# Graph layer and mixture of experts on one core: the weights' low halves and the start of the edge count are put in another order

### Which function is being tuned?

```python
deg = max(segment_sum(ones, dst), 1)
xl = layernorm(x)
h = xl @ W_self.T + (segment_sum(xl[src], dst) / deg) @ W_neigh.T + bias
x = x + layernorm(h) * gamma + beta
xl = layernorm(x)
x = x + shared_experts(xl) + routed_experts(xl, top 6 of 64, capacity 234)
```

### What does the change do?

The weights' rounding on ScalarE moves ahead of the square root of the row statistics. GpSimd subtracts for the first weight; VectorE subtracts for the second inside the loop, behind groups 3 and 4 (the fourth and fifth). ScalarE's one-hot work waits for the table of edges and no longer for the table of windows. The places of group 0 are set before the window table is finished, and the four register loads stand between the row statistics. Three small operations on token validity move behind the loop. At the end the parts (8, 9) and (9, 10) become one, and two pairs of semaphores are merged into single ones that count.

```diff
-JOINS = ((0, 2), (2, 4), (4, 6), (6, 8), (8, 9), (9, 10))
+JOINS = ((0, 2), (2, 4), (4, 6), (6, 8), (8, 10))
...
 # GpSimd, behind its constants
+            for c in range(0, DC, 2):
+                pool.wait_ge(s_sh, c // 2 + 1)
+                g.tensor_tensor(out=flat(ws_lo[:, c:c + 2, :]), in0=flat(ws[:, c:c + 2, :]),
+                                in1=flat(ws_hi[:, c:c + 2, :]).bitcast(F32), op=ALU.subtract).then_inc(s_sl, 1)
...
 # TensorE, half_project
-                        pe.wait_ge(s_sl, DC)
+                        pe.wait_ge(s_sl, DC // 2)
...
+                elif k == 2:
+                    pe.wait_ge(s_snl, DC // 2)
...
-            pe.wait_ge(s_win, 1)
             for g in range(NG):
...
 # ScalarE
-            act.wait_ge(s_win, 1)
+            act.wait_ge(s_edge, 1)
             act.wait_ge(s_cst, 3)
             distance(0)
             for g in range(3):
                 distance(g + 1)
                 low_hot(g)
+            def gnn_high(k):
+                act.wait_ge((s_w, s_wn)[k], 16)
+                for c in range(0, DC, 2):
+                    A.activation(flat((ws_hi, wn_hi)[k][:, c:c + 2, :]), flat((ws, wn)[k][:, c:c + 2, :]), ACT.Copy
+                                 ).then_inc(s_sh, 1)
+
+            gnn_high(0)
+            gnn_high(1)
             act.wait_ge(s_var, 1)
             A.activation(sd[:, :], ve[:, :], ACT.Sqrt).then_inc(s_sqrt, 1)
             act.wait_ge(s_ln, 1)
             normalise(0)
-            for k, (a, b) in enumerate(((ws, ws_hi), (wn, wn_hi))):
-                act.wait_ge((s_w, s_wn)[k], 16)
-                for c in range(0, DC, 2):
-                    A.activation(flat(b[:, c:c + 2, :]), flat(a[:, c:c + 2, :]), ACT.Copy).then_inc(s_sh, 1)
...
 # VectorE; the table of windows is finished between places(0, ...) and places(1, ...)
-            first = [first_node(n) for n in range(4)]
-            for g in range(2):
-                for b in range(2):
-                    places(g, b)
...
+            for b in range(2):
+                places(0, b)
...
+            V.tensor_copy(wtab[:, :, :], wtab_f[:, :, :]).then_inc(s_win, 1)
+            for b in range(2):
+                places(1, b)
+            first = []
             dve.wait_ge(s_x, 32)
             for w in range(NT):
                 own.mark(V.bn_stats(stat[:, w, :], xs[:, w, :]))
+                if w == 1:
+                    dve.wait_ge(s_win, 1)
+                if 1 <= w < 5:
+                    first.append(first_node(w - 1))
...
             for g in range(2):
                 for b in range(2):
                     add_half(g, b)
                     next_places(g + 2, b)
-            for k, (a, hi_, lo_) in enumerate(((ws, ws_hi, ws_lo), (wn, wn_hi, wn_lo))):
-                for c in range(0, DC, 2):
-                    dve.wait_ge(s_sh, 2 * k + c // 2 + 1)
-                    V.tensor_tensor(flat(lo_[:, c:c + 2, :]), flat(a[:, c:c + 2, :]), flat(hi_[:, c:c + 2, :]).bitcast(F32),
-                                    ALU.subtract).then_inc(s_sl, 1)
...
                 next_places(g + 2, 1)
+                if g in (3, 4):
+                    c = 2 * (g - 3)
+                    dve.wait_ge(s_sh, 3 + g - 3)
+                    V.tensor_tensor(flat(wn_lo[:, c:c + 2, :]), flat(wn[:, c:c + 2, :]), flat(wn_hi[:, c:c + 2, :]).bitcast(F32),
+                                    ALU.subtract).then_inc(s_snl, 1)
...
 # VectorE, the last adds
                     add_even(2)
+                    add_odd(9)
                     add_even(4)
-                    add_odd(9)
-                    add_even(5)
```

More of the change, by code:

```diff
@@ L336, in gnn_moe @@
         s_win = sem("windows_known")
+        s_snl = sem("w_neigh_low")
+        s_edge, s_at = sem("edges_in_rows"), sem("places_known_of_edges")
         s_w0, s_w0b = sem("windows_begin"), sem("windows_spread")
@@ L396, in gnn_moe @@
         s_pick, s_put, s_fa = sem("last_rows_picked"), sem("last_y_spread"), sem("odd_sums_added")
-        e_yh = sem("last_y_high"), sem("last_second_y_high")
-        e_yl = sem("last_y_low"), sem("last_second_y_low")
+        e_yh, e_yl = sem("last_y_high"), sem("last_y_low")
         s_odd, s_even, s_oi = sem("odd_sums_final"), sem("even_sums_final"), sem("odd_sums_in")
@@ L471, in _ @@
                 else:
-                    sp.wait_ge(s_join[0], (1, 0, 2, 0, 3, 4)[k])
+                    sp.wait_ge(s_join[0], (1, 0, 2, 0, 3)[k])
                 sp.dma_start(rows_of[0][:, a:b, :], even_sb[:, a:b, :]).then_inc(s_all, 16)
@@ L479, in _, with flat @@
             g = nc.gpsimd
+            def flat(a):
+                return a.rearrange("p a n -> p (a n)")
             g.memset(zero_f[:, :], 0.0).then_inc(s_zc, 1)
@@ L628, in count_more @@
             def count_more():
+                pe.wait_ge(s_win, 1)
                 total = pe.value_load(wtab[0:1, 3, NW - 1:NW], min_val=0, max_val=MORE * NW)
@@ L877, in spread_both @@
                     spread(w, 0, True, False)
-                pe.wait_ge(e_yh[1], 1)
-                pe.wait_ge(e_yl[1], 1)
+                pe.wait_ge(e_yh, 2)
+                pe.wait_ge(e_yl, 2)
                 for w in range(NT):
@@ L920, in expert_body @@
                     pe.wait_ge(s_pick, 2)
-                    pe.wait_ge(e_yh[0], 1)
-                    pe.wait_ge(e_yl[0], 1)
+                    pe.wait_ge(e_yh, 1)
+                    pe.wait_ge(e_yl, 1)
                     with pe.If(r[2 * U - 1] > r[2 * U - 2]):
@@ L1186, in y_high @@
                 A.activation(flat(xt[0][h][0][:, :, :]), ps[:, 4 * h + 3, :], ACT.Copy, scale=kept[h][U - 1][:, :]
-                             ).then_inc(e_yh[h], 1)
+                             ).then_inc(e_yh, 1)
             def y_both(e, s, more, r0, r1):
@@ L1286, in _, with ends_of @@
             dve.wait_ge(s_eT, 1)
[L1287 to L1293, removed]
+            def ends_of(j, op):
+                return V.tensor_reduce(wrow[0:1, j, :], ps[0:1, 7, j * ET:(j + 1) * ET].rearrange("p (g t) -> p g t", t=WT),
+                                       AX.X, op)
@@ L1294, in _ @@
+            ends_of(0, ALU.min).then_inc(s_w0, 1)
+            own.mark(ends_of(1, ALU.max))
             dve.wait_ge(s_w0, 1)
+            own.mark(V.tensor_copy(wtab_f[:, 0, :], wrow[:, 0, :]))
             own.wait()
-            own.mark(V.tensor_copy(wtab_f[:, 0, :], wrow[:, 0, :]))
             own.mark(V.tensor_tensor(wrow[:, 1, :], wrow[:, 1, :], wrow[:, 0, :], ALU.subtract))
             dve.wait_ge(s_eT, 2)
-            own.mark(V.tensor_copy(edge[:, :], ps[0:EP, 6, 0:3 * ET]))
+            V.tensor_copy(edge[:, :], ps[0:EP, 6, 0:3 * ET]).then_inc(s_edge, 1)
@@ L1301, in _ @@
             own.wait()
             own.mark(V.tensor_scalar(wint[:, :], wrow[:, 1, :], 1639.0, None, ALU.mult))
+            dve.wait_ge(s_edge, 1)
             dve.wait_ge(s_w0b, 1)
[L1304 to L1307, removed]
+            V.tensor_tensor(away[:, :].rearrange("p (g t) -> p g t", t=WT),
+                            edge[:, 2 * ET:3 * ET].rearrange("p (g t) -> p g t", t=WT),
+                            ps[0:EP, 5, 0:NW].rearrange("p (g a) -> p g a", a=1).broadcast_to([EP, NW, WT]),
+                            ALU.subtract).then_inc(s_at, 1)
@@ L1308, in _ @@
             own.wait()
             own.mark(V.tensor_single_scalar(wint[:, :], wint[:, :], 16, ALU.arith_shift_right))
-            own.mark(V.tensor_tensor(place_f[:, :], away[:, :], edge[:, ET:2 * ET], ALU.add))
+            dve.wait_ge(s_at, 1)
+            V.tensor_tensor(place_f[:, :], away[:, :], edge[:, ET:2 * ET], ALU.add).then_inc(s_at, 1)
+            dve.wait_ge(s_at, 2)
+            V.scalar_tensor_tensor(out=place_f[:, :], in0=away[:, :], scalar=float(WIN), in1=place_f[:, :],
+                                   op0=ALU.is_lt, op1=ALU.mult).then_inc(s_at, 1)
@@ L1311, in _ @@
             own.wait()
-            own.mark(V.scalar_tensor_tensor(out=place_f[:, :], in0=away[:, :], scalar=float(WIN), in1=place_f[:, :],
-                                            op0=ALU.is_lt, op1=ALU.mult))
             own.mark(V.tensor_copy(wtab_f[:, 1, :], wint[:, :]))
[L1315 to L1323, removed]
             def places(g, b):
@@ L1387, in keep_self @@
                 dve.wait_ge(s_self, w + 1)
+                if w == 0:
+                    dve.wait_ge(s_vec, 48)
                 V.tensor_tensor(flat(t_t[:, bass.ds(w, 1), :]), ps[:, 5, :], bias_b[:, :], ALU.add).then_inc(s_selfc, 1)
@@ L1403, in z_low @@
                                 ALU.subtract).then_inc(s_zl, 1)
-            first = [first_node(n) for n in range(4)]
-            for g in range(2):
-                for b in range(2):
-                    places(g, b)
+            dve.wait_ge(s_cst, 3)
+            dve.wait_ge(s_at, 3)
+            for b in range(2):
+                places(0, b)
+            own.wait()
+            dve.wait_ge(s_cst, 13)
```

(17 more changed lines are left out.)

### Where does the old version spend its time?

The page is one execution under the profiler, slowest core; times in us unless marked ns, Lnnn a source line. Parts: engine busy times, 40 slices in busy tenths (PEclk is TensorE's granted clock), DMA queues, the critical chain, the costliest instruction groups (busy, mean ns, idle before and its releaser), DMA issues.

```text
span 791.5 us, 15436 instructions
## 1 busy us (share of the span) xinstructions
PE 732.7 (93%) x3599; PEld 583.1 (74%) x3600; DVE 634.4 (80%) x1392; ACT 562.4 (71%) x988; POOL 296.5 (37%) x206
## 2 busy tenths in 40 slices
PE   2499998899999999899999999999999989999994
PEld 1266666777777777687888888887888868888873
DVE  6999997688879885679888766888766796777966
ACT  7888873566645665679878866988766786778940
POOL 2000000000000002248667765856765565775622
PEclk9599999999999999999999999999999999999998
DMA  8000009211118002579999998999988997998758
GB/s 299 2 1 1 2 15 225 80 53 64 70 62 338 27 27 82 197 226 332 337 342 320 309 296 251 265 306 341 335 273 241 276 352 249 290 305 264 216 146 290
DMA packets 57539, 160.46 MB, mean 203 GB/s; under 512 B 12984, under 2 KB 13112, under 8 KB 56848
## 3 DMA queue, kind: packets, MB, share of 16 engines
q1 hardware_dynamic: 36096, 125.80, 44.0%
q0 software_dynamic: 21392, 34.10, 19.2%
HBM read 144.02 MB, written 34.57 MB: 226 GB/s over the span
## 4 chain that ended last, share of the span: by engine, by line
PE 57%; issue 18%; DVE 11%; DMA 8%; ACT 4%; ACTq 1%; POOL 1%; POOLq 0%; DVEq 0%; SPq 0%
PE ps L838 39%; PE ps L658 10%; DMA xs<-beta 4%; PE ps L831 3%; DVE w_lo L1712 2%; DMA xn<-t_rows,tokidx 2%; PE ps L851 2%; DVE st L1483 1%; DMA out<-t_t,tokidx 1%; ACT w_hi L1155 1%; PE ps L706 1%; DMA wbufs<-out 1%; PE ps L646 1%; DVE xs L1510 1%; DVE zone L1507 1%
## 5 line engine op out<-in xcount | busy, mean ns | idle before, releaser
L525 POOL DMA_INDIRECT xn<-t_rows,tokidx x91 | 120.4, 1323 | 250.7 <-DVE tokidx L1653 194.8
L1712 DVE TENSOR_TENSOR w_lo<-wbufs,w_hi 128x1024 fp32r<-128x1024 f32 x128 | 155.9, 1218 | 4.9 <-ACT w_hi L1155 3.4
L838 PE MATMUL ps<-w_hi,xt_hi 128*128 128x512 f32 x364 | 148.3, 407 | 3.5 <-DVE w_lo L1712 2.8
L838 PE MATMUL ps<-w_hi,xt_lo 128*128 128x512 f32 x364 | 142.3, 391 | 0.0
L838 PE MATMUL ps<-w_lo,xt_hi 128*128 128x512 f32 x364 | 142.0, 390 | 0.0
L1155 ACT ACTIVATE w_hi<-wbufs 128x1024 fp32r<-128x1024 f32 x128 | 129.4, 1072 | 3.6 <-PE ps L658 1.7
L529 POOL DMA_INDIRECT out<-t_t,tokidx x49 | 92.1, 1879 | 64.7 <-ACT t_t L1179 41.6
L529 POOL DMA_INDIRECT odd_sums<-t_t,tokidx x40 | 72.5, 1813 | 52.5 <-issue 29.9
L1731 DVE TENSOR_TENSOR hh<-ps,sil 128x256 f32<-128x256 f32 x91 | 38.5, 424 | 65.4 <-ACT sil L1168 64.6
L1168 ACT ACTIVATE sil<-ps 128x256 f32<-128x256 f32 x91 | 34.9, 384 | 71.1 <-PE ps L838 71.0
L838 PEld LDWEIGHTS ps<-w_hi,xt_hi 128*128 128x128 f32 x364 | 68.4, 188 | 20.2 <-DVE w_lo L1712 5.1
(11 more groups left out here) (258 smaller groups left out, 1614.5 us busy)
## 6 DMA issues: line engine op xcount, KB each, us to landing
wbufs<-expert_w SPq DMA_DIRECT2D x64, 1536.0 KB, 10.8
xs<-beta POOLq DMA_DIRECT2D x1, 2560.0 KB, 28.7
t_rows<-zone SPq DMA_DIRECT2D x10, 256.0 KB, 2.0
out<-xs SPq DMA_DIRECT2D x10, 256.0 KB, 2.5
odd_sums<-xs SPq DMA_DIRECT2D x10, 256.0 KB, 2.0
wbufs<-odd_sums SPq DMA_DIRECT2D x1, 2560.0 KB, 9.6
xs<-x SPq DMA_DIRECT2D x1, 2304.0 KB
zone<-shared_gu SPq DMA_DIRECT2D x1, 2048.0 KB, 11.7
```

The costliest lines, as they stand in the source:

```text
L525: g.indirect_dma_start(gx[h][e % U], None, t_dram, listed(e, h), bounds_check=N - 1, oob_is_err=False).then_inc(done, 16)
L838: m = T.matmul(ps[:, bank, :], a[i][:, c, :], b[j][:, c * D:(c + 1) * D], start=(c == 0 and p == 0), stop=(c == chunks - 1 and p == 2))
L1712: V.tensor_tensor(w_lo[s % 2][:, cols], wbuf[s][:, cols], w_hi[s % 2][:, cols].bitcast(F32), ALU.subtract).then_inc(e_wl, 1)
```

### What were the times without the change?

| | us |
|---|---|
| time, median of three | 792.29 |
| profiled execution, its own time | 793.25 |
| its span in the trace | 791.5 |
| TensorE busy in the span | 732.7 (93%) |
| VectorE busy | 634.4 (80%) |
| ScalarE busy | 562.4 (71%) |
| GpSimd busy | 296.5 (37%) |

### What happened to the run time?

The edit saved 0.62% of the run time.

The changed kernel takes 788.14 us (median of eight runs, 784.65 to 791.44) against 792.73 us for the kernel before beside it (791.78 to 793.95): a ratio of 0.9938, 95% interval 0.9918 to 0.9957, or 4.9 us less (3.4 to 6.5). The profiled execution took 787.55 us with a span of 785.8 us.

The account below looks back on a forecast made before the run. VectorE, full once the edge count runs, was taken to bound what follows. It gains 2.8 + 4.7 - 2.4 = 5.1 us, less 0.5 us for the square root: about 5 us, 787.3 us, range 785.0 to 789.8.

Parts of the forecast that it names:

- What bounds the stage: Edge count, from about 33 us: VectorE is full once running, everything behind waits, so a shift should reach the end.
- The first weight's subtractions, taken off VectorE: Before the loop: giving the first weight's low half to GpSimd takes 2.36 us off VectorE.
- The second weight's subtractions, moved into the loop behind groups 3 and 4: 2.36 us leave the front, 2.4 us are charged inside the loop; falling into gaps, they may cost less.
- The early start: Before the loop: spreading four register loads between row statistics saves VectorE 2.8 us; ScalarE starts on the edge table, keeping up.
- What holds the square root: Before the loop: the second weight's arrival now holds up the square root; 0.5 us taken off the gain.
- The prediction's strongest way to a time of 792 us: Row statistics: GpSimd and VectorE hold each other up, returning some 5 us; doubted; within 0.3% 0.12, slower 0.04.
- TensorE's clock: In the early loop TensorE is still at its low clock, so the moved half may cost under 2.4 us.
- The tail: End of the kernel: changes little; two last adds become one, and the last store doubles.

Follow-up runs that it names:

- the kernel with the early start alone: Changed kernel with the weights as before: rounded behind the first normalised tile, all four subtractions on VectorE before group 2; ratio 0.9967 to the kernel before.
- the weights' part of the change alone: Changed kernel with its early start undone: one-hot work and places wait for the window table, register loads ahead of the statistics; ratio 0.9962 to the kernel before.

### Why was the prediction right, and where its terms were off?

The prediction was 787.3 us, in a range of 785.0 to 789.8; the median is 788.14 us. Main cause: the edge count is bound by VectorE, and the change takes work and waits out of VectorE's queue ahead of and in the first groups. The first add of the count's ninth group, behind which VectorE is full, moved from 48.25 to 42.21 us, and the lead of 6.04 us was still 5.56 us where the first expert begins.

- **What bounds the stage (VectorE is full once the count runs, and all behind it waits): right.** VectorE was busy for 19.98 of 20.00 us from 60 to 80 us before and for 20.00 of 20.00 us after. The lead of 6.04 us at the ninth group passed on almost whole: 5.54 us were left where the row stage begins. In both traces the row stage starts when the additive load of beta lands. The last normalised tile that this load waits for came 6.46 us earlier (106.55 against 113.01 us), but the transfer took 29.6 instead of 28.7 us; the prediction had no term for that.
- **The first weight's subtractions, taken off VectorE: right, 2.4 us predicted, 2.5 us measured.** With them back on VectorE and all else as changed, the way from the first add to the ninth group took 22.06 instead of 19.52 us, and 2.9 us of gain were left (1.2 to 4.4), in an interval that overlaps that of the whole (3.4 to 6.5): the loss is clear at the ninth group, not in the time.
- **The second weight's subtractions, moved into the loop behind groups 3 and 4: the sum set them at nothing gained, and they gave 1.85 us.** The text had said that they may fall into gaps, and the sum took their full 2.4 us off again. With the two operations put back ahead of the loop (3.9 us of gain, 2.5 to 5.3), VectorE waited 0.49 and 0.90 us for TensorE, as it had waited 0.49 and 1.09 us in the kernel before, and the way to the ninth group took 21.37 instead of 19.52 us. Inside the loop they fill time in which VectorE would have stood.
- **The early start (one-hot work on the edge table, early places, register loads between the statistics): 2.3 us predicted (2.8 less 0.5), 1.4 us at the first add in the trace of the changed kernel, and 1.6 us at the ninth group when it was run alone.** The four register loads did vanish from VectorE's idle time (2.81 us). But VectorE came to the row statistics before x had arrived and waited 0.82 us for it, a wait that the prediction left out, so the statistics began 2.23 us earlier (12.99 against 15.22 us). The square root behind them came only 1.11 us earlier (21.19 against 22.30 us), since it was held for about a microsecond where the prediction took 0.5 us. And 0.32 us of the 1.4 us are not the early start's: the three small operations on token validity, which stood ahead of the first add, moved behind the loop into a wait, and the sum had no term for them.
- **What holds the square root: half seen.** The prediction named the second weight's arrival ahead of it, and that is one of two holds. ScalarE's table load ended at 21.17 us, behind that weight's rounding; VectorE's last small operation on the statistics took 1.19 instead of 0.17 us and ended at 21.15 us, as GpSimd's subtractions did at 21.13 us. Without either, VectorE's operation would have ended at 20.13 us (19.96 + 0.17). Each hold alone is enough: with the second weight rounded behind the first normalised tile, so that ScalarE was free, the square root started at 21.82 us, as GpSimd's work ended (21.75 us), and with GpSimd's work gone it started at 21.72 us, as the table load ended (21.71 us). Both holds were gone in the kernel with the early start alone, and the square root still started at 21.08 us, as VectorE's operation ended there (21.04 us): the statistics had begun later (13.41 us, after 1.23 us of waiting for x), and the register loads left 0.48 us idle between them. So without the holds the square root waits for VectorE's own statistics, which would have ended between 19.8 and 21.5 us in the five traces with the early start, as x arrived and the register loads fell.
- **GpSimd against VectorE: rightly doubted for the row statistics.** The prediction's strongest way to a time of 792 us was that GpSimd's subtractions stretch VectorE's row statistics by some 5 us. It took this from two adds at the tail, which read two tensors each (one of 512 columns took 2.80 us there instead of 0.69 us). The ten operations took 6.13 us with GpSimd beside them and 6.03 us without. The hold came at one operation of 10 columns instead, and in the changed kernel it cost about a microsecond that ScalarE would have cost anyway. The Trainium skill, page "SBUF — State Buffer", section "Who interferes with whom", says that VectorE and GpSimd share one pair of ports as an exclusive lock, which a `tensor_scalar` can need and an operation with one SBUF input in the plain mode does not. The traces agree: in all four kernels with GpSimd's subtractions the small `tensor_scalar` ended 0.02 to 0.03 us behind GpSimd's end, and the statistics were not held up.
- **TensorE's clock: low for the first products without harm, once the subtractions stand in the loop.** The prediction put VectorE's gaps down to the low clock. In the changed kernel the products of 512 columns take 0.40 us from 30 us on, where the kernel before had 0.63 us until 40 us, so the clock is the higher of its two levels (2.4 against 1.2 GHz) about ten microseconds sooner, after TensorE had been busy for 3.72 instead of 2.52 of the 4.00 us from 24 us on. With the weights' part of the change alone the first six of these products still took 0.63 us, and the way to the ninth group was 19.52 us, the same; with the second weight's subtractions ahead of the loop they took 0.63 us too, and it was 21.37 us. And with TensorE filled up in the kernel before, its products took 0.39 us, the ninth group came 2.08 us earlier, but the time was 1.1 us longer (0.1 to 2.2). At the ninth group a full queue on VectorE or a faster TensorE removes the same waits; why the second brought nothing in the end is open: its trace is of the shortest of its ten executions (792.02 us, median 795.11 us).
- **The tail: right that it changes little.** From the first add of the last rows to the end it took 17.04 against 16.69 us, within what other executions show.

The parts sum to 1.4 + 2.5 + 1.85 = 5.8 us at the ninth group, against 6.04 us in the changed kernel. Less 0.5 us up to the row stage that makes 5.3 us, against 5.56 us in the trace at the first expert. The prediction's own terms add up to 4.6 us (2.8 + 4.7 - 2.4 - 0.5), which it called about 5 us. The timed gain of 4.9 us (3.4 to 6.5) includes all of these. That the forecast came within a microsecond is in part luck: the early start, the three small operations included, gave 0.9 us less than its terms, and beta's load took 0.5 us that the sum did not have, while the second weight gave 1.85 us that it did not have either. The change run in two halves gave 3.0 us for the weights' part and 2.6 us for the early start; the sum of the two, 5.6 us, agrees with the whole within their intervals, though both halves hold the moved small operations and the joined last adds. Behind the first expert a trace can differ by more than the terms in dispute: from the first expert's activation to the last rows the traces took from 444.3 to 447.9 us.

### What carries over to other kernels?

Where one engine is full from some point on, the gain of rearranging what lies ahead is read at a mark behind which it is full, and not at the start: an early operation that two other engines and an arrival also hold back moves less than its own queue says. Moving work from ahead of a loop into its first turns can be worth more than nothing, if the engine would wait there; look for its waits before counting the moved work at full price. Four register loads with nothing running beside them were 2.81 us of idle time here; between long operations that don't need them they left 0 to 0.61 us.

### What was not expected of the hardware?

- One VectorE operation of 10 columns was held for a microsecond by GpSimd's subtractions (1.19 instead of 0.17 us, ending with them), while ten statistics operations of 512 columns beside them went through at 6.13 against 6.03 us.
- The clock row of a trace can be wrong where it says 1.00. In the changed kernel it says 1.00 for 24 to 33 us, but the eight products from 24.48 us took 3.19 us, 0.40 us each, as four did at a granted clock of 0.50 in the kernel before (1.61 us from 25.59 us); four of them take 0.85 us later in the count. The durations are the better witness.
- Register loads between the statistics are not always free: in three of the five kernels with the early start VectorE stood idle for 0.24, 0.48 and 0.61 us in the middle of the ten operations; in the other two, the changed kernel among them, not at all.
